# Second attention with scores computed twice, once with keys on the partitions, in place of transposed probabilities

### What is the reference?

```python
def _L1_xattn_ref(q, k, v, mask, Wq, bq, Wk, bk, Wv, bv, Wo, bo):
    ...
    Q = _split_heads(q @ Wq.T + bq)
    K = _split_heads(k @ Wk.T + bk)
    V = _split_heads(v @ Wv.T + bv)
    scores = jnp.einsum('bhqd,bhkd->bhqk', Q, K) * DK ** (-0.5)
    scores = jnp.where(mask == 0, -jnp.inf, scores)
    attn = jax.nn.softmax(scores, axis=-1)
    out = jnp.einsum('bhqk,bhkd->bhqd', attn, V)
    out = out.transpose(0, 2, 1, 3).reshape(q.shape[0], q.shape[1], D)
    return out @ Wo.T + bo
...
x = x + _L0_xattn_ref(_layernorm(x, axis=-1), ctx_1024, ...)
x = x + _L0_ffn_ref(_layernorm(x, axis=-1), ...)
x = x + _L1_xattn_ref(_layernorm(x, axis=-1), ctx_1024, ctx_1024, mask_1x1xSxS2_ik0, ...)
x = x + _L1_ffn_ref(_layernorm(x, axis=-1), ...)
```

### Which lines change?

After each score group VectorE takes only the maximum. Once per tile it splits the negated maxima of 16 heads into three bf16 parts, TensorE turns them to the partitions with a product (`turn_shift`), and ScalarE copies them to a moving operand. Then TensorE computes the scores a second time with keys on the partitions (`scores_by_key`), with maximum and mask bias added by one product per pair of heads, and ScalarE takes the exponential straight from PSUM into the place where the transposed probabilities stood. The difference, the transposes and the copy of turned probabilities are gone. The first scores now run four steps ahead, the keys' tile has the two heads of a pair side by side for each sequence, and its buffer is free again only after the second score products. A constant selector is one more input.

```diff
@@ -180,7 +182,7 @@
         count = sb("count", [P, NT, NE])
         comb = sb("comb", [P, NT, NE0])
 
-        Kbd = shared[0:PR, :].bitcast(BF16).rearrange("p (u h c n) -> p u h c n", u=2, h=2, c=HP)
+        Kbd = shared[0:PR, :].bitcast(BF16).rearrange("p (u c b h k) -> p u c b h k", u=2, c=HP, b=GC // S, h=2)
         V2 = sb("V2", [P, B, HP, VC])
         wq_s, wk_s, wv_s = (sb(n, [P, D]) for n in ("wq_s", "wk_s", "wv_s"))
...
@@ -190,12 +192,15 @@
         bo_s = sb("bo_s", [1, D])
         ones_s = sb("ones_s", [1, P])
         crow = sb("crow", [P, D])
-        mask_s = sb("mask_s", [S, S], I32)
-        mbias = sb("mbias", [S, 8, S], BF16)
-        iddup = sb("iddup", [S, 2, S], BF16)
-        smax = sb("smax", [P, 2, 8])
-        sdif = spec[:, :, :, :, :].rearrange("p u a c (h k) -> p u (a c h) k", h=2)
-        prb = qkv[:, :, :, :].rearrange("p u c n -> p u (c n)")
+        mask_s = sb("mask_s", [P, S], I32)
+        shift_st = inv_s[:, :, :].rearrange("p a k -> p (a k)").bitcast(BF16).rearrange("p (h k) -> p h k", k=P)
+        shift_mv = sb("shift_mv", [P, 2, P], BF16)
+        mbias = shift_st[S:P, 0:4, :].rearrange("p h k -> p (h k)")
+        iddup = shift_mv[S:P, 0, :]
+        smax = sb("smax", [P, 2, 2 * 8])
+        srest = sb("srest", [P, 2 * 8])
+        sparts = sb("sparts", [P, 2, PT, 2 * 8], BF16)
+        idb = sb("idb", [P, P], BF16)
         prbT = Ct[:, 0:2 * HB, :].rearrange("p (u j) q -> p u j q", u=2)
         oT = Ct[:, 8:10, :]
...
@@ -309,7 +316,8 @@
         turn_b = [[bank[7], bank[4]], [bank[7], bank[6]], [bank[0], bank[1]]]
         up_b, down_b, logit_b, cb_b, db_b = bank[0:3], bank[3:5], [bank[2], bank[3]], bank[6], bank[5]
         key_b, value_b, crow_b, query_b = bank[0:2], bank[2:4], bank[3], [bank[5], bank[4]]
-        s_b, prbT_b, o_b, ot_b, y_b = bank[0:2], bank[2:4], bank[4:6], bank[6], bank[7]
+        s_b, sT_b, o_b, ot_b, y_b = bank[0:2], bank[2:4], bank[4:6], bank[6], bank[7]
+        shift_b = o_b[1][0:PT * H, 2 * P:3 * P]
         NS = 2 * NT
         QUERY, KEY = 0, 1
...
@@ -368,7 +377,7 @@
                     row = h * SLOTS * DK
                     for run in (3, 2, 1):
                         first = 0 if x == QUERY else PT - run
-                        src = stack[x, c, h, first:first + run].rearrange("a d p t -> (a d) p t")
+                        src = stack[x, c, h, first:first + run].rearrange("a d p (b k) -> (a d) p b k", k=S)
                         sp.dma_start(dst(h)[row:row + run * DK], src).then_inc(signal[c % 2], 16)
                         row += run * DK
 
@@ -376,13 +385,13 @@
                 if c == 0:
                     sp.wait_ge(kbd_zeroed, 1)
                 if c >= 2:
-                    sp.wait_ge(s_ready, 2 * GT * (c - 1))
-                load_stack(KEY, c, lambda h: Kbd[:, c % 2, h], kbd_loaded)
+                    sp.wait_ge(sT_ready, 2 * GT * (c - 1))
+                load_stack(KEY, c, lambda h: Kbd[:, c % 2, :, :, h, :], kbd_loaded)
 
             def load_queries(c):
                 if c == 0:
                     sp.wait_ge(down_ready, NE0 * NG)
-                load_stack(QUERY, c, lambda h: Qst[:, c % 2], qst_loaded)
+                load_stack(QUERY, c, lambda h: Qst[:, c % 2].rearrange("p c (b k) -> p c b k", k=S), qst_loaded)
 
             for c in range(NG):
                 store_parts(KEY, c)
...
@@ -593,11 +602,18 @@
             copy_whole(2 * NG - 2)
             copy_whole(2 * NG - 1)
 
-            def copy_prbT(n):
-                act.wait_ge(prbT_ready, n + 1)
+            def copy_shift(t):
+                act.wait_ge(shift_turned, t + 1)
+                if t >= 2:
+                    act.wait_ge(sT_ready, 2 * (t - 1))
+                copy(shift_mv[0:PT * H, t % 2, :], shift_b).then_inc(shift_ready, 1)
+
+            def exp_scores(n):
+                act.wait_ge(sT_ready, n + 1)
                 if n >= 2:
                     act.wait_ge(pv_done, n - 1)
-                copy(prbT[:, n % 2].rearrange("p b q -> p (b q)"), prbT_b[n % 2][:, :]).then_inc(prbT_copied, 1)
+                nc.scalar.activation(prbT[:, n % 2].rearrange("p b q -> p (b q)"), sT_b[n % 2][:, :], ACT.Exp,
+                                     scale=SCALE).then_inc(probs_ready, 1)
 
             def copy_heads(n):
                 act.wait_ge(pv_done, n + 1)
@@ -611,17 +627,14 @@
                     act.wait_ge(y_ready, t - 1)
                 copy(oT[:, t % 2], y_b[:, 0:P]).then_inc(oT_copied, 1)
 
+            copy_shift(0)
             for n in range(NS + 6):
                 if n < NS:
-                    act.wait_ge(sdif_ready, n + 1)
-                    if n >= 2:
-                        act.wait_ge(prbT_ready, n - 1)
-                    nc.scalar.activation(prb[:, n % 2, :], sdif[:, n % 2].rearrange("p a k -> p (a k)"), ACT.Exp,
-                                         scale=-SCALE).then_inc(prb_ready, 1)
+                    exp_scores(n)
                 if 1 <= n <= NS:
-                    copy_prbT(n - 1)
-                if 2 <= n <= NS + 1:
-                    copy_heads(n - 2)
+                    copy_heads(n - 1)
+                if n % 2 == 0 and n + 2 < NS:
+                    copy_shift(n // 2 + 1)
                 if n >= 7 and n % 2 == 1:
                     copy_oT((n - 7) // 2)
 
...
@@ -833,10 +846,17 @@
                 last.then_inc(down_added, 1)
 
             dve.wait_ge(ld["mask"], 16)
+            dve.wait_ge(ld["selector"], 16)
             dve.wait_ge(ld["ident"], 16)
-            nc.vector.tensor_scalar(mbias[:, :, :], mask_s[:, :].unsqueeze(1).to_broadcast([S, 8, S]), 0.0, MASKED,
+            dve.wait_ge(att_ready, NG)
+            nc.vector.tensor_scalar(shift_st[S:P].rearrange("p a (h k) -> p (a h) k", h=2),
+                                    mask_s[S:P, :].unsqueeze(1).to_broadcast([S, 2 * HP, S]), 0.0, MASKED,
                                     ALU.is_equal, ALU.mult)
-            nc.vector.tensor_copy(iddup[:, :, :], id_s[0:S, 0:S].unsqueeze(1).to_broadcast([S, 2, S])).then_inc(mbias_ready, 1)
+            nc.vector.tensor_copy(shift_st[0:S].rearrange("p h k -> p (h k)"), select_f)
+            nc.vector.memset(shift_mv[0:S], 0.0)
+            nc.vector.tensor_copy(idb[:, :], id_s[:, :])
+            nc.vector.tensor_copy(shift_mv[S:P].rearrange("p u (b k) -> p (u b) k", b=2),
+                                  id_s[S:P, S:P].unsqueeze(1).to_broadcast([S, 4, S])).then_inc(mbias_ready, 1)
             route(0, TOP_EPS)
             for i in range(NE0 * NG):
...
@@ -868,28 +888,39 @@
                     dve.wait_ge(crow_added, 1)
                 nc.vector.tensor_tensor(X[:, t, :], X[:, t, :], y_b[:, P:P + D], ALU.add).then_inc(y_added, 1)
 
+            def split_shift(t):
+
+                if t >= 2:
+                    dve.wait_ge(shift_turned, t - 1)
+                dve.wait_ge(smax_ready, 2 * t + 2)
+                high, middle, low = (sparts[:, t % 2, a, :] for a in range(PT))
+                largest = smax[:, t % 2, :]
+                step(nc.vector.tensor_scalar(high, largest, MAX_FLOOR, -1.0, ALU.max, ALU.mult))
+                settle()
+                step(nc.vector.scalar_tensor_tensor(srest[:, :], largest, MAX_FLOOR, high, ALU.max, ALU.add))
+                settle()
+                step(nc.vector.tensor_scalar(middle, srest[:, :], -1.0, None, ALU.mult))
+                settle()
+                nc.vector.scalar_tensor_tensor(low, srest[:, :], -1.0, middle, ALU.mult, ALU.subtract).then_inc(sparts_ready, 1)
+
             early_norms = {
-                NS: (norm_stats, 0), NS + 2: (norm_stats, 1), NS + 4: (norm_apply, 0), NS + 5: (norm_apply, 1),
-                NS + 6: (norm_stats, 2), NS + 7: (norm_stats, 3)}
-            for n in range(NS + 8):
-                m = n - 4
+                NS + 2: (norm_stats, 0), NS + 4: (norm_stats, 1), NS + 6: (norm_apply, 0), NS + 7: (norm_apply, 1),
+                NS + 8: (norm_stats, 2), NS + 9: (norm_stats, 3)}
+            for n in range(NS + 10):
+                m = n - 6
                 t, half = divmod(m, 2)
                 if n < NS:
                     dve.wait_ge(s_ready, n + 1)
                     sv = s_b[n % 2][:, :].rearrange("p (a k) -> p a k", k=S)
-                    step(nc.vector.tensor_reduce(smax[:, n % 2, :], sv, AX.X, ALU.max))
-                    reduced = steps[0]
+                    nc.vector.tensor_reduce(smax[:, (n // 2) % 2, 8 * (n % 2):8 * (n % 2) + 8], sv, AX.X,
+                                            ALU.max).then_inc(smax_ready, 1)
                 if 0 <= m < NS:
                     dve.wait_ge(heads_turned, m + 1)
                     ob = ot_b[:, 0:P].rearrange("p (j c) -> p j c", j=HB)
                     step(nc.vector.reciprocal(orec[:, m % 2], ob[:, :, PC:VC]))
                     inverted = steps[0]
-                if n < NS:
-                    if n >= 2:
-                        dve.wait_ge(prb_ready, n - 1)
```

(86 more changed lines are left out.)

### What did one profiled run look like?

The page is one execution under the profiler, slowest core; times in us unless marked ns, Lnnn a source line. Parts: engine busy times, 40 slices in busy tenths (PEclk is TensorE's granted clock), DMA queues, the critical chain, the costliest instruction groups (busy, mean ns, idle before and its releaser), DMA issues.

```text
span 504.5 us, 7774 instructions
## 1 busy us (share of the span) xinstructions
PE 388.9 (77%) x2601; PEld 263.4 (52%) x2601; DVE 279.3 (55%) x785; ACT 166.9 (33%) x337; POOL 149.8 (30%) x151
## 2 busy tenths in 40 slices
PE   2998508943899999677999999989127999999910
PEld 2555304532667777443556556558114777676700
DVE  3484893997664666944544544565881444333423
ACT  1332102340333333275454454442003333333312
POOL 1101491264100000308000000012026777777633
PEclk9999856976699999895555555565556999999965
DMA  7700000020690000046251500002001111111253
GB/s 235 256 2 0 0 0 0 2 62 1 227 272 23 1 1 1 1 95 149 49 88 23 105 2 0 1 2 84 0 0 44 47 50 50 47 50 45 47 143 110
DMA packets 19051, 29.19 MB, mean 58 GB/s; under 512 B 4218, under 2 KB 14569, under 8 KB 17860
## 3 DMA queue, kind: packets, MB, share of 16 engines
q1 hardware_dynamic: 16516, 24.02, 17.8%
q0 software_dynamic: 2496, 4.66, 3.5%
HBM read 21.33 MB, written 7.80 MB: 58 GB/s over the span
## 4 chain that ended last, share of the span: by engine, by line
PE 51%; DVE 9%; DMA 6%; issue 3%; POOL 3%; SPq 1%; ACT 1%; POOLq 0%; DVEq 0%; ACTq 0%
PE bank L1012 37%; PE bank L1208 7%; DMA arena<-normed,from_i 3%; PE bank L1297 3%; PE bank L1226 2%; POOL expert_out L491 2%; DMA stack<-arena 2%; DVE xn L687 1%; DMA shared<-expert_out 1%; PE bank L1082 1%; PE bank L1284 1%; DVE shared L972 1%; DVE stats L670 1%; POOL arena L477 1%; DVE X L831 1%
## 5 line engine op out<-in xcount | busy, mean ns | idle before, releaser
L1012 PE MATMUL bank<-w_s,arena 128*128 x390 | 82.5, 347 | 0.0
L447 POOL TENSOR_SCALAR veps<-mv 128x4 f32<-128x4 f32 x16 | 3.7, 228 | 263.9 <-DVE mv L673 263.8
L994 DVE COPY arena<-bank 128x512 f32<-128x512 f32 x39 | 27.0, 691 | 57.2 <-PE bank L1297 57.0
L503 ACT ACTIVATE arena<-bank 128x128 f32<-128x128 f32 (+1 forms) x71 | 23.1, 352 | 98.8 <-PE bank L1284 62.3
L831 DVE SCALAR_TENSOR_TENSOR X<-bank,comb,X 128x128 f32<-128x128 f32 x144 | 40.5, 344 | 23.8 <-PE bank L1012 23.8
L1012 PEld LDWEIGHTS bank<-w_s,arena 128*128 128x128 f32 x390 | 50.1, 193 | 1.5 <-issue 0.6
L1012 PEld LDWEIGHTS bank<-down_s,arena 128*128 128x128 f32 x288 | 37.7, 191 | 18.5 <-issue 16.3
L503 ACT ACTIVATE Ct<-bank 128x128 f32<-128x128 f32 (+1 forms) x80 | 32.2, 405 | 39.3 <-PE bank L1208 30.0
L491 POOL DMA_INDIRECT expert_out<-arena,to_i x39 | 39.3, 1007 | 16.1 <-issue 8.9
L477 POOL DMA_INDIRECT arena<-normed,from_i x39 | 38.0, 975 | 19.8 <-issue 10.4
L1012 PE MATMUL bank<-W,spec 128*128 128x128 f32 (+1 forms) x128 | 39.6, 454 | 1.8 <-ACT arena L503 1.8
(11 more groups left out here) (175 smaller groups left out, 649.5 us busy)
## 6 DMA issues: line engine op xcount, KB each, us to landing
w_s<-in_w SPq DMA_DIRECT2D x2, 2048.0 KB, 11.2
shared<-expert_out SPq DMA_DIRECT2D x8, 256.0 KB, 4.9
stack<-w_s SPq DMA_DIRECT2D x8, 192.0 KB, 2.8
shared<-stack SPq DMA_DIRECT2D x8, 192.0 KB
stack<-arena SPq DMA_DIRECT2D x8, 192.0 KB, 4.8
arena<-stack SPq DMA_DIRECT2D x8, 192.0 KB
X<-in_x_t SPq DMA_DIRECT2D x4, 256.0 KB, 7.5
Ct<-in_c_t SPq DMA_DIRECT2D x4, 256.0 KB, 7.4
```

The costliest lines, as they stand in the source:

```text
L503: return nc.scalar.activation(dst, src, ACT.Copy)
L994: nc.vector.tensor_copy(ehT[:, i % 2], eht_b[i % 2][:, :]).then_inc(ehT_copied, 1)
L1012: return nc.tensor.matmul(dst, lhsT, rhs, start=start, stop=stop, **kw)
```

### What were the times without the change?

| | us |
|---|---|
| time, median of 3 runs | 505.3 (503.95 to 506.5) |
| span of the profiled execution | 504.5 |
| TensorE (PE) busy | 388.9 (77%) |
| VectorE (DVE) busy | 279.3 (55%) |
| ScalarE (ACT) busy | 166.9 (33%) |
| GpSimd (POOL) busy | 149.8 (30%) |
| first mask bias of the second attention | at 229.8 |
| last transpose of probabilities | at 335.2 |

### What did the forecast say?

TensorE was taken to set the pace in the second attention. From 505.3 us: 2 saved on its steps, 2 added for filling, 1 for VectorE preparation, 3 for key stalls, about 509 us, range 499 to 524.

### Faster or slower?

Run time went up by 3.7%.

| kernel | time, median | against the kernel before, 95% interval | profiled span |
|---|---|---|---|
| before | 505.15 us (503.95 to 506.5, 4 runs) | 1 | 504.5 |
| after | 524.97 us (521.08 to 529.77, 4 runs) | 1.037 (1.0327 to 1.0412) | 519.3 |

The change is slower by 3.7%. One of its four executions (529.77 us) was a slow one, with a lower granted clock over the whole program (0.756 against 0.764 to 0.769), and the ratio is taken without it. The profiled execution is the shortest of the four (521.08), so what the trace shows is a loss of 14.8 us in span, while the median lost 19.8.

The account below looks back on a forecast made before the run.

Parts of the forecast that it names:

- the key loads: Second attention, last two key groups with queries behind them: 3 us of TensorE stalls in all, but it could be 20.
- The estimate of a piece: Key landing tile: each 128 B piece holds a DMA engine 20 to 60 ns, 8 to 23 us a group of 6144.
- the time to hide the load: Last two key groups: loading may start after scores by key, about 4.5 steps, 15 us, before use.
- The step that failed: Second attention: TensorE sets the pace, so subtraction and probability copy taken from VectorE and ScalarE pay nothing.
- the product train: TensorE, each step: bf16 products of 1024 columns take 0.93 us, replacing four f32 transposes of 1.04 us.
- Turning the maxima: TensorE in the second attention: turning the split maxima adds 0.06 us a step.
- the 2 us of gain in the sum: TensorE's own time in the second attention: 0.05 us saved in each of 32 steps, 2 us in all.
- The filling: Start of the second attention: four score groups and split, turned, copied maxima before the first exponential cost 2 us.
- The larger VectorE preparation: Ahead of the first routing: more VectorE preparation costs 1 us.
- The rival forecast: Second attention: bf16 products at 0.85 us or less, key loads hidden, ending at 500 us; faster by over 0.5%: 0.24.

### Why was the prediction wrong in its size and right in its direction?

The prediction was slower, 509 us, 499 to 524; measured were 525.0, just beyond its upper end. The direction came partly from the right cause, key loads that are no longer hidden, and the size was missed by two terms: the key loads were put too low, and ScalarE's order was put at nothing. Taken piece by piece:

- **Main cause, and the mis-sized term: the key loads, 9.1 of the 19.8 us.** The prediction gave their stalls 3 us, "but it could be 20". The keys' interleaved tile makes rows land in pieces of 128 B; with the tile filled in large pieces instead (keys then in other places, so the values differ, all work kept) the kernel took 515.8 us in place of 525.0, and TensorE's two waits for keys and queries inside the attention vanished although the tile is released after the same product as in the change. The estimate of a piece (20 to 60 ns) held, about 32 ns by the two traces, and so did the time to hide the load (predicted 15 us, measured 16.8 from issue to the moment that TensorE ran dry). What was missed is the length of the whole load. At 32 ns the keys alone are 12 us over 16 engines; the prediction named the queries behind them but gave them no time, and it had no term for the issue: six DMAs of keys take the queue 8 us in place of 2. Issue to use is 20.4 us, in large pieces the load was over after about 13; how much of this is issue and how much the engines' own time no run separates. The waits were 5.6 us in the traced execution, and 9.2 us in the trace where the copy of the turned output was moved first and the steps were shorter. The other 3.5 of the 9.1 us that large pieces saved in the median stand in no trace as a wait for keys. The Trainium skill (DMA: Bandwidth & Descriptors, Specifications) names 512 B as the smallest transfer at full rate and a read-modify-write below it. The traces agree with the direction, about 32 ns for 128 B against 60 ns for about 1 KB in the kernel before, so a byte costs over four times as much; that a read-modify-write is behind it no run here shows.

- **The step that failed: the work of VectorE and ScalarE "pays nothing; what counts is TensorE's own time".** From ScalarE's 48% busy time between 240 and 320 us I took it that ScalarE could not matter, and its order had no term in the sum. It mattered through its order. The new kernel copies a step's heads in the same step, and the copy of the turned output stands behind them, so the output product of a tile began 0.37 us later and took 0.16 us longer. A pair of steps took 7.49 us, before 6.88; with the copy moved to the front of the step and nothing else, 6.96. Moved alone it saved 2.8 us of the median, not clear of noise (ratios 1.0319, 1.027 to 1.0367, and 1.037, 1.0327 to 1.0412): in its trace TensorE waited 3.6 us longer for the keys and 4.0 us longer for split maxima. Moved where the keys landed in large pieces, it saved 7.4 (515.8 to 508.4 us, ratios 1.0201 and 1.0055), clear of noise.

- **TensorE's own work: right about the product train, wrong about the sign.** The prediction took the products that replace four transposes (1.04 us a step) at 0.93 us. They take 0.96 with the gap to the next product. Turning the maxima takes 0.23 us a tile, I had taken 0.12. Together the 2 us of gain in the sum became a loss of 0.08 us a tile, 1.3 us in all (a pair of steps of 6.96 us less 6.88 before, 16 tiles). That dense bf16 products with full weights run close to a column a cycle was borne out: 1024 columns in 0.85 us at the 1.2 GHz level.

- **The filling: right in kind, and it hid a collision.** The prediction put 2 us on the slower start of the attention. In the traced execution of the change TensorE waited 2.9 us for the first split of the maxima, where the kernel before waited 0.4 for VectorE's difference. In two other traces (the copy moved alone, the large pieces alone) it was over 7 us. The steps of the split read and write only SBUF, and GpSimd's addition of a row to all of X is 4.5 us long: the step of the split that began beside it ended with it, 4.42 us in place of 0.17. With the addition held back in the change alone, the first wait was still 2.9 us and no gain was clear of noise. With the copy first, the large pieces and an earlier issue of scores in place, holding that addition back brought 507.85 to 506.09 us, ratio 1.0058 to 1.0009. The GPSIMD Engine Reference of the Trainium skill (Specifications) says that GpSimd's SBUF interfaces are shared with VectorE, with contention for instructions in a 2-port mode or with two SBUF inputs; these traces agree in that the slow steps read SBUF and the maxima from PSUM beside them kept their time. That the tensor-scalar steps, which have one input, ran in such a mode no trace shows.

- **The larger VectorE preparation, predicted 1 us: nothing.** The first mask bias started at 229.87 us, before at 229.81. Nor did the keys of groups 0 and 1 delay it, which took the queue 30.5 us to issue from 132 us on, in place of 4.4.

- **The rival forecast (500 us, if the products were dense and loads hidden)** had its first condition met and its second not. Even with the four named losses removed (small pieces, ScalarE's order, the late issue of two score groups, GpSimd's addition) the kernel only drew level: 506.09 us, 1.0009 (0.9989 to 1.003).

So the loss of 19.8 us in the median is, kernel by kernel: 9.1 us with the small pieces gone, 7.4 more with ScalarE's order put right, about 2.3 for the filling and GpSimd's addition (508.39 us at 1.0055 to 506.09 at 1.0009), and 0.9 left, within the measurement. The shares of the first two depend on the order in which they are removed. What stays open is why the change's executions differ so much, 521.1 to 525.2 us in three of the four, when those of the kernel before lie within 504 to 507. The collision with GpSimd's addition was tried as the cause, and with the addition held back the kernel still took 521.3 to 526.7 us, 1.0379 (1.0317 to 1.0442). The trace is of the shortest execution, so it accounts for 14.8 of the 19.8 us only.

### What carries over to other kernels?

When a layout is changed to please a matmul operand, count the contiguous bytes that the DMA now writes and redo the time from buffer release to first use, with the issue time and whatever queues behind it. An engine that is half idle can still hold the bottleneck: whenever a consumer is moved earlier in a pipeline, look in each engine's program for older work that now stands behind it. And remove suspected losses together as well as alone: here the second one was worth 2.8 us alone, within noise, and 7.4 once the first was gone.

### What was not expected of the hardware?

- A VectorE operation on 128x16 numbers in SBUF lasted 4.42 us beside a GpSimd addition of 128x2048 (4.49 us), in the traces of the copy moved alone and of the large pieces alone, and 0.17 us without one; reductions of 128x512 from PSUM beside the same addition kept their 0.64 to 0.69 us. Both kinds of step were hit, tensor-scalar (3.23 us) and scalar-tensor-tensor (4.42 us).
- A DMA of keys whose destination pieces are 128 B takes the issuing queue 8.04 us for six, against 2.12 us in large pieces. In the window from 265 to 269 us the DMA share reads 1.29, more than all 16 engines can be busy, so packet times overlap there, and the 32 ns of a small piece are packet time, not time in which an engine did nothing else.
